# Eight groups of four heads and an opening of four heads, in a gated cross-attention block

## The chip, the cores and the metric

One core of one Trainium2 chip runs the whole kernel. The metric is the device time in microseconds (us) of one execution; of the kernel before three runs were taken: 957.37, 958.16 and 958.84, median 958.16.

## What is computed

The block has two halves, each with a gate `tanh(g)`. The first is a long convolution over 512 positions for 32 heads of 8 channels in 16 batches; the second is a feed-forward with 4-bit weights of 512 to 2 x 1408 to 512. Cut to what matters:

```python
kv  = einsum('bhil,bhjl->bijhl', k, v)
y   = causal_conv(kv, ssm_kernel)
out = einsum('bijhl,bhil->bjhl', y + kv * D, q)
x   = x + tanh(g_xattn) * out
gate, up = layernorm(x) @ dequant_fp4(gate_up)
h   = silu(gate) * up
y   = h @ dequant_fp4(down)
x   = x + tanh(g_ffn) * y / rms(y)
```

`k` and `v` are both the context, `q` is the normalised `x`. The rows of the feed-forward are (batch, channel) pairs, and its columns the 512 positions. Of one head there are 16 x 8 = 128 rows.

## The kernel before, in words

**A head** is 128 rows. Its attention goes through all engines. `stats` (DVE) takes the peak of the context and the moments of x; POOL makes scalars of them (`q_scalars`). PE turns the rows to columns (`turn_c`, `turn_q`, L490) and ScalarE (ACT) takes them over (`take_c`, `take_q`); from head 8 on the columns are loaded instead and scaled by POOL. POOL forms products of columns (`pairs`, L829), ACT their fp16 upper parts (`pairs_high`, L692), POOL the lower parts (`pairs_low`, L855). PE convolves them with a Toeplitz matrix of the taps in four output blocks n = 0 to 3 (`conv`, L544), DVE weighs each block by q (`weigh`, L986 to L994), and the terms are summed: by DVE (`sum_terms`, L1005), or for the first heads by PE with an identity (`gather`, L521, with `take_sums` on ACT behind it). PE turns the result back (`turn_out`, into `turn_a`), DVE adds it to x (`add_attention`, L1014 to L1023), POOL and ACT normalise, PE turns the rows (`turn_x`), and ACT and DVE split them into two fp16 parts (`x_high`, `x_low` at L1029). Since `turn_c` and `turn_out` share the bank `turn_a`, `turn_c` of the next head waits until `add_attention` has read it (`x1_ready`).

**A group** is the feed-forward of some heads together. The gate and up products have 22 tiles of 128 outputs, each in four steps k over 128 positions (`gate_up_step`, L565 and L567: two matmuls a step); between two steps ACT rescales the tile in its bank (`rescale`, L724). So a group has 88 steps, whatever its width. `silu` (ACT), `make_h` (DVE, L1038), `h_high` (ACT) and `h_low` (POOL) follow; three banks (`BANKS`) take tiles in turn, and a tile's first step waits until its bank has been read by `silu` or `make_h`. The down product of a head (`down`, L593 to L595, 33 matmuls) and the rest of its row (`square_y`, `y_scalars`, `finish`) follow one group later.

**Groups before:** nine of them, two of two heads (`SIZES`, L59: 256 columns a step) and seven of four (512 columns).

**Order.** No scheduler: a table `TICKS`, which every engine runs through in order, sets it. A gate step stands at one tick in four of a tile; a head's stages stand in a window of ticks (`WINDOWS`, L99), some 22 ticks wide, one group ahead of the head's own group. Before the table stands an opening, written out by hand on each engine, for heads 0 and 1. In the opening two banks pairs serve `conv` in turn (`conv_home`, L286); in the table there is one.

**Weights.** The 4-bit weights are unpacked by DVE: the gate and up weights in six batches (`gate_weights`, L1080, seven instructions a batch, the last batch half as wide), the down weights in three (`down_weights` at L1108 with `unpack`, at ticks 40, 56 and 72: `DOWN_AT`, L155). Before, all six gate batches and `split_scales` (five small instructions for the down weights' scales) stand in the opening.

## Time and profile before

| | |
|---|---|
| time, median of 3 runs | 958.16 us (957.37 to 958.84) |
| the profiled execution's own time | 957.33 us |
| its span | 955.5 us |
| PE busy | 856.6 us, 90% |
| VectorE (DVE) busy | 628.8 us, 66% |
| ScalarE (ACT) busy | 605.1 us, 63% |
| GpSimd (POOL) busy | 641.2 us, 67% |
| mean granted clock of PE | 0.978 |

The page gives busy shares of the whole span. The views used below cut the span at the first step of a group: a stretch from one group's first step to the next one's is called that group's stage, the stretch before the first group's the opening. In a view by stage each row is a stretch from A to B us, its length, and then the busy time of PE, PE's weight loads, DVE, ACT and POOL with their numbers of instructions, the granted share of PE's clock, the share of time that the DMA engines were busy, and GB/s. In a timeline each row is a start in us, a duration in us, the engine, the line of the kernel, the operation with its output and inputs, and in brackets the idle time of the engine before it with what ended it. PE's busy time is modelled and includes time at a lower clock.

### The profile page before, as it was taken

The page shows a single profiled execution, that of the slowest core. Times are in us where ns is not written, and L with a number is a line of the kernel's source. Part 1 is how long each engine was busy: PE and PEld are TensorE (multiplying, and loading weights), DVE is VectorE, ACT ScalarE, POOL GpSimd, SP SyncE. Part 2 cuts the span into 40 slices and gives each one's busy share as a digit, 9 for nine tenths or more (in the row PEclk, how much of TensorE's full clock was granted, in tenths as well). Part 3 has the DMA queues.
Part 4 walks back from the last instruction along what each step waited for, and adds up shares of the span by engine and source line. Part 5 has one row for each costly group of instructions (what it writes and reads, how often), then busy time and mean ns, then how long its engine had stood idle before and what let it go on. Part 6 is the DMA issues. An engine that isn't in the chain of part 4 may idle for free.

```text
span 955.5 us, 14357 instructions
## 1 busy us (share of the span) xinstructions
PE 856.6 (90%) x5026; PEld 494.9 (52%) x5026; DVE 628.8 (66%) x1265; ACT 605.1 (63%) x1044; POOL 641.2 (67%) x656
## 2 busy tenths in 40 slices
PE   2966757799899899999999999999999999999997
PEld 1854435566455455555555555555555555543343
DVE  6787887787776777767677777777767766521110
ACT  3235666666766766777667676666677666677740
POOL 6544435568888888888888788878887897122221
PEclk9987898999999999999999999999999999999999
DMA  5103101144443434443333343433344320000001
GB/s 168 50 25 90 34 12 34 34 80 91 90 80 89 89 80 90 90 91 90 70 79 84 63 77 91 88 88 87 90 90 89 90 69 12 12 12 12 22 13 43
DMA packets 80119, 64.16 MB, mean 67 GB/s; under 512 B 51312, under 2 KB 61168, under 8 KB 79920
## 3 DMA queue, kind: packets, MB, share of 16 engines
q1 hardware_dynamic: 79040, 61.06, 28.1%
q10 hardware_dynamic: 1008, 2.20, 0.7%
q8 instruction: 40, 0.66, 0.4%
q14 instruction: 31, 0.25, 0.1%
HBM read 54.71 MB, written 8.53 MB: 66 GB/s over the span
## 4 chain that ended last, share of the span: by engine, by line
PE 66%; DVE 13%; ACT 9%; issue 5%; POOL 5%; DMA 1%; ACTq 0%; POOLq 0%; DVEq 0%
PE conv L544 17%; PE gate_up L565 12%; PE gate_up L567 11%; PE y_sum L594 6%; PE y_sum L595 6%; PE y_sum L593 6%; ACT gate_up L724 3%; ACT pair_hi L692 3%; DVE o_cols L1005 2%; POOL pair L829 2%; DVE z L986 2%; PE turn_a L490 2%; DVE z L989 2%; PE turn_b L490 1%; PE gate_up L544 1%
## 5 line engine op out<-in xcount | busy, mean ns | idle before, releaser
L724 ACT ACTIVATE gate_up<-gate_up,step_scale 128x512 f32<-128x512 f32 (+1 forms) x594 | 356.1, 615 | 197.7 <-PE gate_up L567 193.9
L565 PE MATMUL gate_up<-xn_cols,w_gu 128*128 128x512 f16 (+1 forms) x792 | 283.2, 360 | 36.2 <-ACT gate_up L724 17.8
L567 PE MATMUL gate_up<-xn_cols,w_gu 128*128 128x512 f16 (+1 forms) x792 | 282.2, 359 | 0.0
L544 PE MATMUL conv<-pair_hi,t_in 128*128 128x288 f16 x1232 | 255.8, 290 | 20.5 <-DVE z L994 16.4
L1005 DVE TENSOR_REDUCE o_cols<-z 128x128 f32<-128x1280 f32 x120 | 178.3, 1486 | 3.0
L544 PEld LDWEIGHTS conv<-pair_hi,t_in 128*128 128x128 f16 x1232 | 120.6, 99 | 98.8 <-DVE z L994 23.3
L1038 DVE SCALAR_TENSOR_TENSOR silu_g<-gate_up,step_scale,silu_g 128x512 f32<-128x512 f32 (+1 forms) x99 | 68.2, 688 | 136.9 <-PE gate_up L567 135.0
L829 POOL TENSOR_TENSOR pair<-c_cols 128x1024 f32<-128x1024 f32 x64 | 144.2, 2253 | 20.6 <-ACT c_cols L676 17.1
L855 POOL TENSOR_TENSOR pair_lo<-pair,pair_hi 128x1152 f16<-128x1152 f32 x64 | 151.9, 2387 | 0.9 <-ACT pair_hi L692 0.7
L565 PEld LDWEIGHTS gate_up<-xn_cols,w_gu 128*128 128x128 f16 x792 | 78.0, 98 | 125.4 <-ACT gate_up L724 52.5
L986 DVE TENSOR_TENSOR z<-conv,q_cols 128x512 f32<-128x512 f32 x124 | 85.3, 688 | 81.1 <-PE conv L544 80.4
L544 PE MATMUL conv<-pair_lo,t_in 128*128 128x288 f16 x616 | 128.2, 290 | 0.0
L887 POOL TENSOR_TENSOR h_even<-silu_g,h_even 128x512 f16<-128x512 f32 (+1 forms) x55 | 58.4, 1061 | 88.1 <-ACT h_even L732 87.8
L567 PEld LDWEIGHTS gate_up<-xn_cols,w_gu 128*128 128x128 f16 x792 | 78.4, 99 | 48.0
L714 ACT ACTIVATE silu_g<-gate_up,step_scale 128x512 f32<-128x512 f32 (+1 forms) x99 | 63.6, 643 | 43.9 <-PE gate_up L567 40.4
L692 ACT ACTIVATE pair_hi<-pair 128x1152 f16<-128x1152 f32 x64 | 74.3, 1162 | 7.4 <-POOL pair L831 7.3
L544 PEld LDWEIGHTS conv<-pair_lo,t_in 128*128 128x128 f16 x616 | 61.2, 99 | 16.3
L887 POOL TENSOR_TENSOR h_odd<-silu_g,packed_gu 128x512 f16<-128x512 f32 x33 | 38.3, 1159 | 44.8 <-ACT packed_gu L732 44.5
L989 DVE TENSOR_TENSOR z<-conv,q_cols 128x384 f32<-128x384 f32 x124 | 68.1, 549 | 0.0
L593 PE MATMUL y_sum<-w_dn,h_even 128*128 128x512 f16 x165 | 62.5, 379 | 0.0
L594 PE MATMUL y_sum<-w_dn,h_even 128*128 128x512 f16 x165 | 62.5, 379 | 0.0
L595 PE MATMUL y_sum<-w_dn,h_even 128*128 128x512 f16 x165 | 62.5, 379 | 0.0
(148 smaller groups left out, 1180.7 us busy)
## 6 DMA issues: line engine op xcount, KB each, us to landing
c_cols<-ctx_columns SPq DMA_DIRECT2D x24, 384.0 KB, 4.9
q_cols<-x_columns SPq DMA_DIRECT2D x24, 384.0 KB, 6.0
c_in<-ctx SPq DMA_DIRECT2D x64, 128.0 KB
t_in<-toeplitz_taps SPq DMA_DIRECT2D x32, 256.0 KB, 6.1
out<-x SPq DMA_DIRECT2D x64, 128.0 KB
x_in<-x SPq DMA_DIRECT2D x62, 128.0 KB
col_factors<-factor_rows SPq DMA_DIRECT2D x12, 192.0 KB, 5.0
more_factors<-factor_rows SPq DMA_DIRECT2D x12, 192.0 KB, 5.1
```

What stands on the lines that cost most here:

```text
L544: mm = pe.matmul(conv_home(head, n)[:, half, 0:PAIRS], w, m[:, head % 2, 2 * b + half, :], start=(b == 0 and part == 0 and m is pair_hi), ...
L565: pe.matmul(bank, w, xn_cols[:, g % 2, 0, k, columns(g)], start=(k == 0), stop=False, skip_group_check=(k > 0))
L567: mm = pe.matmul(bank, w, xn_cols[:, g % 2, 1, k, columns(g)], start=False, stop=True, skip_group_check=(k > 0))
L593: pe.matmul(bank, h_at(g, 0, c, rows), w_dn[:, 0, c, :], start=(c == 0), stop=False)
L594: pe.matmul(bank, h_at(g, 0, c, rows), w_dn[:, 1, c, :], start=False, stop=False)
L595: mm = pe.matmul(bank, h_at(g, 1, c, rows), w_dn[:, 0, c, :], start=False, stop=(c == IC - 1))
L692: act.activation(pair_hi[:, head % 2, 4 * n:4 * n + 4, :], pair32[:, 4 * n:4 * n + 4, :], ACT.Copy).then_inc(pairs_hi, 1)
L724: act.activation(bank, bank, ACT.Copy, scale=step_scale[:, k, up * IC + u:up * IC + u + 1]).then_inc(step_scaled, 1)
L829: pool.tensor_tensor(pair32[:, g, 0:4 * HALF].rearrange("p g (d c) -> p g d c", d=4), spread(first, 0, 4), spread(first, 8, 4), ALU.mult). ...
L855: pool.tensor_tensor(pair_lo[:, head % 2, g, :], pair32[:, g, :], pair_hi[:, head % 2, g, :], ALU.subtract).then_inc(pairs_lo, 1)
L986: dve.tensor_tensor(spread(first[:, :, 0:HALF], 2 * (HALF + 8), 4), spread(y, HALF, 4), spread(ql, 0, 4), ALU.mult).then_inc(z_filled, 1)
L1005: dve.tensor_reduce(o_cols[:, head % 2, n, :].rearrange("p (g c) -> p g c", g=2), z[:, n % 2].rearrange("p g (s c) w -> p g c s w", s=SLOT ...
```

## The change

All eight groups have four heads, so the two narrow groups become one wide one, and 88 steps go. The opening holds four heads instead of two: heads 2 and 3 are written into it on every engine, with the two bank pairs for `conv` and with PE's `gather` in place of DVE's sum. Batches 0 to 3 of the gate weights stay in the opening, batch 2 and 3 now each at the head of a loop over heads 2 and 3; batch 4 moves to tick -4, batch 5 and `split_scales` to ticks 6 and 8 of the first group. The packed down weights are loaded by SP at tick 8 into the place of the packed gate weights, instead of by ACT early on; their unpacking stays at ticks 40, 56 and 72, which are now ticks of a group of four heads' width with four heads' windows beside it. The window of head 4 begins ten ticks before the first group's first step.

```diff
-SIZES = [2, 2] + [QUAD] * ((HEADS - QUAD) // QUAD)
-GROUPS = len(SIZES)
-FIRST_HEAD = [sum(SIZES[:g]) for g in range(GROUPS + 1)]
-GROUP_OF = [g for g in range(GROUPS) for _ in range(SIZES[g])]
+GROUPS = HEADS // QUAD
 X1_SLOTS = 9
 
-EARLY = 2
+
+OPEN = QUAD
+EARLY = OPEN
...
-WINDOWS = [None, None, 0, 34] + [GROUP_TICKS * (2 + n // QUAD) - 10 - (QUAD - n % QUAD) * HEAD_TICKS
-                                 for n in range(HEADS - QUAD)]
-WINDOWS.append(WINDOWS[-1] + HEAD_TICKS)
+WINDOWS = [GROUP_TICKS * (n // QUAD) - 10 - (QUAD - n % QUAD) * HEAD_TICKS for n in range(HEADS + 1)]
...
-for _n in range(2, HEADS + 1):
-    _wide = WINDOWS[_n + 1] - WINDOWS[_n] if _n < HEADS else HEAD_TICKS
+for _n in range(OPEN, HEADS + 1):
     _stages = (WINDOW + (TURNING if _n + 1 < TURNED else LOADING)
                + (LOADING_AHEAD if _n + 2 >= TURNED else []))
     for _at, _stage, _shift, *_rest in sorted(_stages, key=lambda stage: stage[0]):
         _own = _n + _shift
-        if _own < EARLY and _stage == "sum":
-            _stage = "gather"
-        if _own < HEADS and (_shift >= 0 or _n > 2):
-            place(WINDOWS[_n] + _at * _wide // HEAD_TICKS, _stage, _own, *_rest)
+        if _own < HEADS:
+            place(WINDOWS[_n] + _at, _stage, _own, *_rest)
...
-place(0, "store_scales")
-place(8, "spread_scales")
+place(-4, "unpack_gate", 4)
+place(6, "unpack_gate", 5)
+place(8, "split_scales")
+place(8, "load_down")
+place(8, "store_scales")
+place(16, "spread_scales")
...
-        spare = even_words[:, GW:2 * GW]
-        sizes = [spare[:, 0:VW], spare[:, DN:2 * DN]]
-        signs = [spare[:, VW:2 * VW], spare[:, VW + DN:VW + 2 * DN]]
-        unpacked = spare[:, 2 * VW:2 * VW + 4 * DN]
-        packed_dn = spare[:, 2 * VW + 4 * DN:2 * VW + 4 * DN + DW]
+
+        gate_size, gate_sign = x1[:, X1_SLOTS - 2, :].bitcast(I32), x1[:, X1_SLOTS - 1, :].bitcast(I32)
+        packed_dn = packed_gu[:, 0:DW]
+        sizes = [packed_gu[:, DW + n * DN:DW + (n + 1) * DN] for n in (0, 1)]
+        signs = [packed_gu[:, DW + n * DN:DW + (n + 1) * DN] for n in (2, 3)]
+        unpacked = packed_gu[:, DW + 4 * DN:DW + 8 * DN]
...
-            return conv_banks[n % 2 if head < 2 else 0]
+            return conv_banks[n % 2 if head < OPEN else 0]
...
+            def load_down():
+                sp.wait_ge(w_scaled, len(GATE_BATCHES))
+                sp.dma_start(packed_dn, dn_packed).then_inc(dn_loaded, 16)
...
+            for head in range(2, OPEN):
+                conv(head, 0, 0)
+                conv(head, 1, 0)
+                conv(head, 1, 1)
+                turn_out(head - 1)
+                turn_c(head + 1)
+                gather(head, 0)
+                for b in range(3):
+                    conv(head, 2, b)
+                turn_x(head - 1)
+                gather(head, 1)
+                for b in range(LB):
+                    conv(head, 3, b)
+                turn_q(head + 1)
+                gather(head, 2)
+                gather(head, 3)
+            turn_out(OPEN - 1)
...
-            act.dma_start(packed_dn, dn_packed).then_inc(dn_loaded, 16)
...
+            for head in range(1, OPEN):
+                scale_rows(head + 1)
+                make_q(head + 1)
+                take_sums(head, 0)
+                normalise(head - 1)
+                take_sums(head, 1)
+                take_c(head + 1)
+                x_high(head - 1)
+                pairs_high(head + 1, 0)
+                take_sums(head, 2)
+                take_q(head + 1)
+                take_sums(head, 3)
+                pairs_high(head + 1, 1)
...
-            norm_scalars(0)
-            q_scalars(2)
-            attention_factor(2)
-            pairs(2, 0)
-            pairs(2, 1)
-            pairs_low(2, 0)
-            norm_scalars(1)
-            pairs_low(2, 1)
-            q_scalars(3)
-            attention_factor(3)
-            for tick in range(LAST_TICK):
+            for head in range(2, OPEN + 1):
+                norm_scalars(head - 2)
+                q_scalars(head)
+                attention_factor(head)
+                pairs(head, 0)
+                pairs(head, 1)
+                pairs_low(head, 0)
+                pairs_low(head, 1)
+            q_scalars(OPEN + 1)
+            attention_factor(OPEN + 1)
...
-            gate_weights(2)
             weigh(1, 2)
             dve.wait_ge(w_small, 5)
             dve.tensor_scalar(col(NORM_D), col(REC_D), 2.0 ** 14, None, ALU.mult).then_inc(w_small, 1)
             dve.tensor_scalar(col(H_S), col(REC_W), col(REC_W), 2.0 ** -18, ALU.mult, ALU.mult).then_inc(w_small, 1)
             dve.tensor_scalar(col(INV), col(REC_W), col(REC_W), col(REC_D), ALU.mult, ALU.mult).then_inc(w_small, 1)
+            stats(3)
             x_low(0)
             weigh(1, 3)
             dve.wait_ge(w_small, 8)
             dve.tensor_scalar(col(INV2), col(INV), 2.0 ** -10, None, ALU.mult).then_inc(w_small, 1)
             dve.tensor_scalar(step_scale[:, LB - 1, IC:GU], gate_s[:, LB - 1, IC:GU], col(H_S), None,
                               ALU.mult).then_inc(step_ready, 1)
-            gate_weights(3)
-            add_attention(1)
             dve.wait_ge(w_small, 9)
             dve.tensor_scalar(col(EPS3), col(INV2), col(INV2), RMS_EPS, ALU.mult, ALU.mult).then_inc(w_small, 1)
-            gate_weights(4)
-            x_low(1)
-            stats(3)
-            gate_weights(5)
-            split_scales()
             dve.wait_ge(w_small, 10)
-            for tick in range(LAST_TICK):
+            for head in range(2, OPEN):
+                gate_weights(head)
+                weigh(head, 0)
+                add_attention(head - 1)
+                weigh(head, 1)
+                stats(head + 2)
+                weigh(head, 2)
+                x_low(head - 1)
+                weigh(head, 3)
...
+                    elif stage == "unpack_gate":
+                        gate_weights(*what)
+                    elif stage == "split_scales":
+                        split_scales()
```

On **DVE in the opening, behind head 1's last weigh** (`step_scale` at L1229; the seven instructions of a gate batch from L1089 to L1106; `add_attention` from L1014), before:

```order
L1228 TENSOR_SCALAR const<-const 128x1
L1229 TENSOR_SCALAR step_scale<-gate_s,const 128x11
L1089 TENSOR_SCALAR packed_gu<-packed_gu 64x512
L1091 TENSOR_SCALAR h_even<-packed_gu 128x512
L1092 TENSOR_SCALAR h_even<-packed_gu 128x512
L1095 TENSOR_TENSOR h_even<-h_even 128x512
L1100 TENSOR_SCALAR w_gu<-h_even 128x4x128 x2
L1106 TENSOR_SCALAR w_gu<-w_gu 128x4x512
L1014 SCALAR_TENSOR_TENSOR x<-turn_a,head_small,x_in 128x512
```

and with the change (the same lines are L1237, L1097 to L1114 and L1022; `weigh` is L994 to L1002, and the spare rows of x1 take the half-unpacked words):

```order
L1237 TENSOR_SCALAR step_scale<-gate_s,const 128x11
L1240 TENSOR_SCALAR const<-const 128x1
L1097 TENSOR_SCALAR packed_gu<-packed_gu 64x512
L1099 TENSOR_SCALAR x<-packed_gu 128x512
L1100 TENSOR_SCALAR x<-packed_gu 128x512
L1103 TENSOR_TENSOR x<-x 128x512
L1108 TENSOR_SCALAR w_gu<-x 128x4x128 x2
L1114 TENSOR_SCALAR w_gu<-w_gu 128x4x512
L994 TENSOR_TENSOR z<-conv,q_cols 128x2x4x64
L997 TENSOR_TENSOR z<-conv,q_cols 128x2x192
L1002 TENSOR_TENSOR z<-conv,q_cols 128x2x64
L1022 SCALAR_TENSOR_TENSOR x<-turn_a,head_small,x_in 128x512
```

Here the batch before `add_attention` of head 1 is batch 3 before, batch 2 now, and head 2's first weigh stands between batch and add.

On **POOL in the opening**, from the end of head 2's pairs (L831) on, with the low parts at L855 and `norm_scalars` at L879 and L881, before:

```order
L831 TENSOR_TENSOR pair<-c_cols 128x4x32
L855 TENSOR_TENSOR pair_lo<-pair,pair_hi 128x1152
L879 TENSOR_TENSOR head_small<-head_small,const 128x1
L881 TENSOR_TENSOR head_small<-head_small 128x1
L855 TENSOR_TENSOR pair_lo<-pair,pair_hi 128x1152
```

and with the change (the same lines are L839, L863, L887 and L889; `q_scalars` is L869 to L874):

```order
L839 TENSOR_TENSOR pair<-c_cols 128x4x32
L863 TENSOR_TENSOR pair_lo<-pair,pair_hi 128x1152 x2
L887 TENSOR_TENSOR head_small<-head_small,const 128x1
L889 TENSOR_TENSOR head_small<-head_small 128x1
L869 TENSOR_TENSOR head_small<-head_small,const 128x1
L872 TENSOR_TENSOR head_small<-head_small 128x1
L874 TENSOR_TENSOR head_small<-head_small 128x1
L881 TENSOR_TENSOR head_small<-head_small,tap_factor 128x1
```

The norm scalars, which wait for `add_attention` of head 1, no longer stand between the two low parts.

On **DVE ahead of a group's first step**, from head 4's second weigh to `x_low` of head 3 (L1029), for which the group's first step waits, before:

```order
L986 TENSOR_TENSOR z<-conv,q_cols 128x2x4x64
L989 TENSOR_TENSOR z<-conv,q_cols 128x2x192
L994 TENSOR_TENSOR z<-conv,q_cols 128x2x64
L1005 TENSOR_REDUCE o_cols<-z 128x128
L1038 SCALAR_TENSOR_TENSOR silu_g<-gate_up,step_scale,silu_g 128x256
L1029 TENSOR_TENSOR xn_cols<-turn_b,xn_cols 128x4x128
```

and with the change (`sum_terms` is L1013, `x_low` L1037):

```order
L994 TENSOR_TENSOR z<-conv,q_cols 128x2x4x64
L997 TENSOR_TENSOR z<-conv,q_cols 128x2x192
L1002 TENSOR_TENSOR z<-conv,q_cols 128x2x64
L1097 TENSOR_SCALAR packed_gu<-packed_gu 64x512
L1099 TENSOR_SCALAR x<-packed_gu 128x512
L1100 TENSOR_SCALAR x<-packed_gu 128x512
L1103 TENSOR_TENSOR x<-x 128x512
L1108 TENSOR_SCALAR w_gu<-x 128x4x128 x2
L1114 TENSOR_SCALAR w_gu<-w_gu 128x4x512
L1013 TENSOR_REDUCE o_cols<-z 128x128
L1037 TENSOR_TENSOR xn_cols<-turn_b,xn_cols 128x4x128
```

The group is the second narrow one before and the first wide one now; a whole gate batch stands between the weigh and `x_low`, and there is no `make_h`, since no group runs yet.

## Rows read from the trace of the kernel before

**Rows 1.** The profile page, busy us and share of the span of PE.

```profile
PE 856.6 (90%) x5026; PEld 494.9 (52%) x5026; DVE 628.8 (66%) x1265; ACT 605.1 (63%) x1044; POOL 641.2 (67%) x656
```

**Rows 2.** Busy time by stage: stretch in us, its length, each engine's busy time, clock.

```profile
core 0: us, PE busy (x) PEld busy (x) DVE busy (x) ACT busy (x) POOL busy (x), PEclk, DMA share, GB/s
0.00:72.35 72.35, 43.86 (x313) 36.25 (x313) 57.33 (x132) 21.96 (x39) 39.55 (x39) 0.94 0.27 80
72.35:153.53 81.18, 54.85 (x362) 36.54 (x363) 65.31 (x154) 48.65 (x110) 34.62 (x43) 0.85 0.18 45
153.53:242.41 88.88, 74.31 (x534) 51.34 (x535) 68.36 (x144) 58.64 (x125) 64.14 (x68) 0.98 0.30 61
242.41:339.83 97.42, 87.46 (x514) 49.39 (x515) 71.75 (x143) 67.79 (x109) 82.68 (x81) 1.00 0.41 86
339.83:442.04 102.21, 100.39 (x581) 56.71 (x581) 71.94 (x143) 70.52 (x113) 85.09 (x86) 1.00 0.39 82
```

**Rows 3.** Timeline of the opening: start us, duration, engine, line, operation (wait before it).

```profile
39.59 0.41 PE L544 MATMUL conv<-pair_hi,t_in 128*128 128x288 f16 x2
...
42.14 0.68 DVE L986 TENSOR_TENSOR z<-conv,q_cols 128x512 f32<-128x512 f32 x1
...
43.40 0.74 DVE L1014 SCALAR_TENSOR_TENSOR x<-turn_a,head_small,x_in 128x512 f32<-128x512 f32 x1
...
44.24 0.63 PE L490 MATMUL turn_a<-ident,c_in 128*128 128x128 f32 x4 [1.57 <-issue]
...
49.96 2.21 PE L521 MATMUL y_sum<-z,ident 128*128 128x128 f32 x18
...
52.38 0.59 ACT L675 ACTIVATE c_cols<-turn_a 128x512 f32<-128x512 f32 x1
...
58.67 2.56 POOL L855 TENSOR_TENSOR pair_lo<-pair,pair_hi 128x1152 f16<-128x1152 f32 x1
```

**Rows 4.** Timeline of the opening, two gate batches on DVE, POOL beside the first.

```profile
14.30 0.53 DVE L1089 TENSOR_SCALAR packed_gu<-packed_gu 64x512 int32<-64x512 int32 x1
...
14.86 2.35 DVE L1091 TENSOR_SCALAR h_even<-packed_gu 128x512 int32<-128x512 int32 x1
...
17.48 2.55 POOL L855 TENSOR_TENSOR pair_lo<-pair,pair_hi 128x1152 f16<-128x1152 f32 x1
...
17.84 2.74 DVE L1095 TENSOR_TENSOR h_even<-h_even 128x512 int32<-128x512 int32 x1
...
22.02 0.68 DVE L986 TENSOR_TENSOR z<-conv,q_cols 128x512 f32<-128x512 f32 x1
...
47.05 0.42 DVE L1089 TENSOR_SCALAR packed_gu<-packed_gu 64x512 int32<-64x512 int32 x1
...
50.45 0.69 DVE L986 TENSOR_TENSOR z<-conv,q_cols 128x512 f32<-128x512 f32 x1
```

**Rows 5.** Timeline: the instruction ahead of gate batch 3; the first of five scale instructions.

```profile
56.55 1.78 DVE L1229 TENSOR_SCALAR step_scale<-gate_s,const 128x11 f32<-128x11 f32 x1
...
76.49 0.24 DVE L1136 TENSOR_SCALAR scale_parts<-scales,const 128x44 f32<-128x44 f16 x1
```

**Rows 6.** Timeline, end of the first narrow group: add_attention of head 3, next group's first step.

```profile
141.58 0.74 DVE L1014 SCALAR_TENSOR_TENSOR x<-turn_a,head_small,x_in 128x512 f32<-128x512 f32 x1
...
153.53 0.28 PE L565 MATMUL gate_up<-xn_cols,w_gu 128*128 128x256 f16 x1
```

**Rows 7.** Busy time in the three down batches and behind two of them.

```profile
107.32:112.00 4.68, 1.70 (x14) 1.41 (x14) 4.64 (x13) 1.13 (x3) 0.00 (x0) 0.91 0.24 63
120.46:127.58 7.12, 4.03 (x28) 2.42 (x28) 7.09 (x13) 4.99 (x9) 2.98 (x2) 1.00 0.00 0
127.58:130.00 2.42, 0.40 (x4) 0.40 (x5) 1.87 (x3) 0.51 (x2) 0.02 (x1) 1.00 0.00 0
135.76:141.18 5.42, 2.24 (x18) 1.76 (x18) 5.26 (x18) 0.90 (x2) 0.00 (x0) 1.00 0.01 3
141.18:145.00 3.82, 1.08 (x5) 0.54 (x6) 3.72 (x11) 2.55 (x6) 1.41 (x3) 0.59 0.00 0
```

79 lines of the change are left out of this document (30 added, 49 removed).

## Prediction, made before the changed kernel was run

> **What bounds the kernel now.** I read the busy shares first, then a table of busy time by stage, then the timeline of the opening and of the unpacking. Over the whole span TensorE (PE) is 90% busy [rows 1], which is the average of two different regimes. From 339.83 us on a group of four heads takes 102.2 us with PE busy 100.4 of them [rows 2]; the seven wide groups behind the start are PE's, and the change leaves each of them as it is. Before that PE is the engine that waits: 28.5 us of the opening's 72.35, 26.3 of the first narrow group's 81.18, 14.6 of the second's 88.88 [rows 2]. VectorE (DVE) is the busier engine there (65.3 of 81.18 in the first narrow group). So the change is decided in the first 340 us, and I compare one point: the end of the group that holds heads 4 to 7. Before, that group is the third, it starts at 242.41 and ends at 339.83 [rows 2]; behind it the work is the same in both kernels. The profiled execution took 957.33 us, 1.83 over its span and 0.83 below the median of 958.16; a difference worked out on its rows is put on the median.
>
> **The opening, four heads instead of two.** In the opening one head follows another by a chain: conv of head 1 starts at 39.59, its second sum on PE ends at 52.17 (49.96 and 2.21), then ScalarE (ACT) takes the next head's columns at 52.38, POOL forms two sets of pairs and the first low part, which ends at 61.23 (58.67 and 2.56) [rows 3]. That is 12.6 and 9.1, 21.6 us a head. After the change head 2's conv can therefore start at 61.2, head 3's at 82.9, head 4's at 104.5. PE has the sums of heads 2 and 3 too, which DVE did before; they lie inside the 12.6.
>
> The gate batches stand in this chain. The change puts batch 2 and batch 3 on DVE ahead of a head's first weigh and of add_attention of the head before it, and PE's turn_c of the next head waits for that add (turn_a is free only then). A batch takes 3.4 us where POOL does nothing (47.05 to 50.45), and 7.7 us where POOL is at its pairs (14.30 to 22.02): the instruction at L1091 takes 2.35 and that at L1095 2.74, where the one ahead of them takes 0.42 or 0.53, and beside them POOL's low part takes 2.55 [rows 4]. In the new order POOL's two low parts follow each other without the norm scalars between them, so I take 7.7. Batch 2 starts where batch 3 starts now, behind the step-scale instruction that ends at 58.3 (56.55 and 1.78) [rows 5], and ends at 66.0; a weigh (1.26, from 42.14 to 43.40) and the add's first instruction (0.74) [rows 3] bring x1_ready to 68.0. PE reaches turn_c 3.1 us after conv's start (39.59 to 44.24 less its wait of 1.57) [rows 3], at 64.3. It waits 3.7, of which 1.6 are already in the 12.6: 2.2 more. For head 3 the batch starts some 2 us earlier against the head, since the step-scale instruction's 1.78 is gone; the same sum leaves 0.3. Head 4's conv starts at 107.0.
>
> From add_attention of head 3 to the next group's first step it takes 11.95 us now (141.58 to 153.53) [rows 6]; the change puts batch 4 between, 3.4 to 7.7, and I take the middle, 5.6, because POOL has one head's pairs there and then waits. **First wide step: 124.6.** Bounds: 119.9 with no delay and three clear batches; 133.9 if each batch meets three POOL instructions instead of two (10.1 us each). SP's loads of heads 5 and 6 wait for turn_c and are issued some 20 us ahead of their use; the down weights' load leaves ACT's queue for SP's, where it waits for the last gate batch with load_taps(6) behind it; that load is wanted only some 20 ticks later, so I cost these at nothing. If SP stood longer, head 6's conv would be late next.
>
> **The first group, four heads wide.** It runs 88 steps of 512 columns with heads 4 to 7, no down product, and 20 us of unpacking. The nearest stage is the third group: 97.42 us with two heads' down products, where the next has four and takes 102.21 [rows 2]. So a down product is worth 2.4 us there, and without any the stage would take 92.6. It turns heads by PE instead of loading them, five more turns of 0.63 [rows 3], 3.2: **95.8** without unpacking. The second narrow group's 88.88 (with half the columns and two downs) stands below it, 97.42 above.
>
> The unpacking is three down batches of 4.7, 7.1 and 5.4 us [rows 7], half a gate batch, 1.7, and five small instructions from 0.24 [rows 5], 1.2: 20.1 us of DVE. In these batches PE was busy 1.70, 4.03 and 2.24 us of their 17.2 [rows 7], so it lost 9.3, 54%. Behind two of them it stood another 4.8 of 6.2 us (127.58 to 130.00 and 141.18 to 145.00) until DVE had made up, 81% in all. I take 68%, the middle: a wide step gives PE twice the columns to run under a batch, but the same three banks. That is 13.7, and **the group takes 109.5**. Bounds: 95.8, if all 20.1 fall into DVE's idle time (20.5 us in the second narrow group [rows 2]); 128.5, if they count in full and each meets POOL as gate batch 0 did (32.7 us, worked out below).
>
> **The group of heads 4 to 7** now carries four down products instead of two: 102.2 instead of 97.4, 4.8 us more. The two narrow groups with all their waits, 170.1 us, are what is removed.
>
> **Sum.** 124.6 + 109.5 + 102.2 = 336.3, against 339.8: 3.5 us less, 953.8 by the profiled execution, 954.6 on the median.
>
> **A rule beside the row.** The rows show DVE's SBUF-to-SBUF instructions standing for about the length of one POOL instruction, and two of a batch's seven doing so [rows 4]. The Trainium skill, "SBUF — State Buffer", section "Who interferes with whom", says that VectorE and GpSimd share a pair of ports as an exclusive lock, so that whichever starts second blocks for the whole of the other's instruction. The trace agrees in kind: 2.35 us at L1091 beside a POOL instruction. Taken to its end, as an estimate from that page's rule, all seven could wait, some 20 us a batch, and three such batches in the opening would put the time near 994; by the row it is 954.6.
>
> **Rivals.**
> - **Hidden unpacking (0.15).** DVE was idle 20.5 of 88.9 us in the second narrow group [rows 2], and all unpacking falls there. First step at 122, group of 97: 18.6 us less, 939.6. For it: the new group has PE work of some 78 us (87.5 of the third group, 12.9 less for two downs, 3.2 more for turns), so PE does not fill 97. Against it: PE busy less than half of each batch [rows 7].
> - **No gain (0.23).** The narrow groups cost little of their own: their steps ran beside the heads, and the heads' pace is what stays. With the 81% the group takes 112.1, the first step comes at 125.5: 339.8, no change, 958. For it: with half the columns PE was idle 14.6 us beside four heads [rows 2].
> - **The lock, slower (0.22).** POOL is busy 64.1 of 88.9 us beside four heads but 34.6 of 81.2 beside two [rows 2], so the unpacking meets it more often: 4.3 us more for each of three down batches (7.7 against 3.4), 2.1 for the half batch, less the 2.4 that the second batch of 7.1 has of it already. At 32.7 us and 68% the group takes 118.0, with the first step at 127.5: 7.9 us more, 966.1. It decides when first step and group together pass 237.6. The Trainium skill's section named above is the rule behind this; the price is from the rows.
> - **The clock, slower (0.08).** The granted clock was 0.85 over the first narrow group and 0.59 behind a batch [rows 2, 7], where PE had stood. At 0.85 the levels of 2.4 and 1.2 GHz stand 70 to 30, so of 110 us 33 run at half; that loses 16 us of PE's work, half of it in waits: 8 more, net 4.5 more, 962.7. Against it: 0.98 with four heads.
>
> **Numbers.** The forecast (a gain of 2 to 8 us) has 0.32, the rest as above. A measurement of this kernel can tell about 0.2%, 1.9 us. Faster by more: 0.32 + 0.15 = 0.47; within: 0.23; slower: 0.22 + 0.08 = 0.30. The range, 943 to 967, leaves out most of the hidden case and the far end of the lock's (a group near 128.5). The cases between -8 and +8 us hold most of it.
>
> **What would show it.** Right: head 4's first weigh near 108 and the first wide step near 125; gate batches 2 and 3 of 7 us or more with a POOL instruction beside a long L1099 or L1103 of the new kernel; a first group near 109 with PE idle behind each unpacking; the second group near 102; everything behind it as before. Wrong: a first step before 118 (the chain of 21.6 us is shorter than one head shows), a first group under 100 (unpacking is hidden) or over 118 (the lock), or a change in the groups from the third on, which the sum holds fixed.

## The result and the profile after

The changed kernel took **976.88 us** (median of four runs, 974.98 to 978.67), the kernel before 957.76 beside it: a ratio of 1.0199, with a 95% interval of 1.0186 to 1.0212. It is slower by 19 us where the prediction had a gain of 3.5, and lies outside the range. The profiled execution took 976.45 us with a span of 974.6.

The page's line of busy times, which answers to [rows 1], shows that TensorE (PE) is as busy as before, 90%, of a longer span:

```profile
PE 874.4 (90%) x4994; PEld 504.3 (52%) x4994; DVE 640.9 (66%) x1246; ACT 591.7 (61%) x964; POOL 640.5 (66%) x645
```

PE was busy 17.8 us more with fewer matmuls recorded (4994 for 5026), part of them at a lower clock. Where that is, the table of busy time by stage says in its column of the granted clock; it answers to [rows 2], with the same columns. The first row is the opening of four heads, the second the first wide group, the third the group of heads 4 to 7, the fourth the one behind it.

```profile
0.00:130.47 130.47, 88.83 (x643) 76.11 (x643) 96.75 (x214) 38.46 (x70) 71.14 (x75) 0.92 0.19 58
130.47:256.85 126.38, 89.15 (x468) 49.92 (x469) 105.52 (x194) 74.97 (x120) 64.76 (x60) 0.84 0.28 55
256.85:359.05 102.20, 100.38 (x581) 56.80 (x581) 71.94 (x143) 70.47 (x113) 85.00 (x86) 1.00 0.39 82
359.05:461.19 102.14, 100.32 (x581) 56.87 (x581) 72.69 (x144) 70.35 (x113) 84.52 (x85) 1.00 0.39 85
```

The point of comparison, the end of the group of heads 4 to 7, comes at 359.05 instead of 339.83, 19.2 us later, and that is the whole difference. Three terms stood in the sum: the first step at 124.6 came at 130.47 (5.9 too late), the first group of 109.5 took 126.38 (16.9 too long), the group of heads 4 to 7 took 102.20 where 102.2 was forecast. In the first group VectorE (DVE) was busy 105.52 of 126.38 us and PE 89.15, at a granted clock of 0.84.

**In the opening** the timeline of gate batch 3 answers to [rows 4]; DVE, POOL and PE of the changed kernel:

```profile
81.41 2.26 POOL L837 TENSOR_TENSOR pair<-c_cols 128x1024 f32<-128x1024 f32 x1
81.98 1.98 DVE L1097 TENSOR_SCALAR packed_gu<-packed_gu 64x512 int32<-64x512 int32 x1
...
84.23 2.55 POOL L863 TENSOR_TENSOR pair_lo<-pair,pair_hi 128x1152 f16<-128x1152 f32 x1
84.48 2.59 DVE L1100 TENSOR_SCALAR x<-packed_gu 128x512 int32<-128x512 int32 x1
...
87.08 2.37 POOL L863 TENSOR_TENSOR pair_lo<-pair,pair_hi 128x1152 f16<-128x1152 f32 x1 [0.29 <-ACT pair_hi L702]
87.10 2.90 DVE L1103 TENSOR_TENSOR x<-x 128x512 int32<-128x512 int32 x1
...
92.70 0.74 DVE L1022 SCALAR_TENSOR_TENSOR x<-turn_a,head_small,x_in 128x512 f32<-128x512 f32 x1
...
93.54 1.09 PE L485 MATMUL turn_a<-ident,c_in 128*128 128x128 f32 x4 [3.81 <-issue]
```

Three of the batch's instructions stand, each beside one of POOL's: 1.98, 2.59 and 2.90 us. The batch began at 81.98 and the next weigh at 91.44, 9.46 us for the 3.4 of a clear batch. The add follows at 92.70, and PE, which waited 3.81 us for it, turns the next head's columns only then. Batch 2 took 7.6 us (59.10 to 66.70) and its add stood at 67.96: the working had 7.7 and 68.0. The table of busy time in PE's stretches right behind the two waits shows a second price; each is, but for one or two matmuls, four turns and the 18 matmuls of one sum:

```profile
68.81:72.86 4.05, 4.05 (x24) 4.01 (x25) 3.95 (x16) 0.80 (x1) 1.77 (x6) 0.64 0.18 58
93.54:98.47 4.93, 4.93 (x23) 4.80 (x24) 4.25 (x17) 0.81 (x1) 1.77 (x6) 0.50 0.27 67
```

The granted clock there was 0.64 and 0.50, the lower level of 1.2 GHz for most of the first and all of the second. At full clock the same four turns and sum take 2.84 (0.63 and 2.21 in [rows 3]); so 1.2 and 2.1 us were lost behind the waits.

**In the first group** the down batches answer to [rows 7]. Busy time in the three blocks (a block here is a batch from its first instruction to DVE's next other one):

```profile
178.62:190.67 12.05, 5.29 (x32) 2.85 (x30) 12.02 (x14) 6.65 (x12) 8.75 (x6) 0.88 0.43 74
206.62:211.31 4.69, 0.92 (x4) 0.11 (x2) 4.66 (x15) 2.76 (x5) 1.04 (x2) 1.00 0.00 0
226.38:238.21 11.83, 4.87 (x30) 2.56 (x27) 11.67 (x18) 5.04 (x9) 7.21 (x5) 0.89 0.38 104
```

4.68, 7.12 and 5.42 us before; 12.05, 4.69 and 11.83 now. POOL was busy 8.75 and 7.21 us of the two long ones and 1.04 of the short one. The timeline of the first block shows how:

```profile
180.03 2.79 DVE L1075 TENSOR_TENSOR packed_gu<-packed_gu 128x256 int32<-128x256 int32 x2
180.19 2.35 POOL L837 TENSOR_TENSOR pair<-c_cols 128x1024 f32<-128x1024 f32 x1 [0.84 <-ACT c_cols L686]
...
182.74 5.62 DVE L1081 TENSOR_SCALAR packed_gu<-packed_gu 128x256 int32<-128x256 int32 x4
183.09 2.28 POOL L837 TENSOR_TENSOR pair<-c_cols 128x1024 f32<-128x1024 f32 x1
...
185.80 2.41 POOL L863 TENSOR_TENSOR pair_lo<-pair,pair_hi 128x1152 f16<-128x1152 f32 x1
...
190.67 1.48 DVE L1013 TENSOR_REDUCE o_cols<-z 128x128 f32<-128x1280 f32 x1
...
194.06 0.66 PE L539 MATMUL conv<-pair_hi,t_in 128*128 128x288 f16 x2 [10.15 <-DVE z L1002]
```

Four small DVE instructions took 5.62 us, and POOL's pairs and low part ran through the same time at little more than their usual length. Behind the block DVE owed a sum, an `x_low` and a weigh, and PE waited 10.15 us for that weigh. The third block has the like: PE's turn at 241.22 had waited 9.98 us.

### The profile page after: what moved, and what is told of

Read it like the earlier page. It is cut to its first block, busy times and chain, and to the rows that moved or that the text cites. A ratio compares the mean times of both kernels' runs of the same rounds, so it can differ in the third digit from the quotient of the medians.

```text
span 974.6 us, 14165 instructions
## 1 busy us (share of the span) xinstructions
PE 874.4 (90%) x4994; PEld 504.3 (52%) x4994; DVE 640.9 (66%) x1246; ACT 591.7 (61%) x964; POOL 640.5 (66%) x645
## 2 busy tenths in 40 slices
DMA packets 80117, 64.14 MB, mean 66 GB/s; under 512 B 51312, under 2 KB 61168, under 8 KB 79920
## 4 chain that ended last, share of the span: by engine, by line
PE 70%; DVE 12%; ACT 7%; issue 5%; POOL 4%; DMA 1%; ACTq 0%; POOLq 0%; DVEq 0%
PE conv L539 18%; PE gate_up L560 12%; PE gate_up L562 11%; PE y_sum L589 6%; PE y_sum L590 6%; PE y_sum L588 6%; PE y_sum L516 3%; ACT gate_up L734 3%; ACT pair_hi L702 2%; POOL pair L837 2%; PE turn_a L485 2%; DVE o_cols L1013 2%; DVE z L994 1%; PE gate_up L539 1%; PE turn_b L485 1%
## 5 line engine op out<-in xcount | busy, mean ns | idle before, releaser
L734 ACT ACTIVATE gate_up<-gate_up,step_scale 128x512 f32<-128x512 f32 x528 | 342.7, 663 | 204.3 <-PE gate_up L562 201.7
L560 PE MATMUL gate_up<-xn_cols,w_gu 128*128 128x512 f16 x704 | 271.1, 385 | 22.5 <-ACT gate_up L734 13.9
L539 PE MATMUL conv<-pair_hi,t_in 128*128 128x288 f16 x1184 | 246.3, 292 | 27.3 <-DVE z L1002 20.8
L562 PE MATMUL gate_up<-xn_cols,w_gu 128*128 128x512 f16 x704 | 270.2, 384 | 0.0
L539 PEld LDWEIGHTS conv<-pair_hi,t_in 128*128 128x128 f16 x1184 | 117.0, 100 | 113.5 <-DVE z L1002 26.4
L1013 DVE TENSOR_REDUCE o_cols<-z 128x128 f32<-128x1280 f32 x112 | 166.3, 1485 | 2.8
L863 POOL TENSOR_TENSOR pair_lo<-pair,pair_hi 128x1152 f16<-128x1152 f32 x64 | 151.8, 2385 | 8.1 <-ACT pair_hi L702 8.0
L1046 DVE SCALAR_TENSOR_TENSOR silu_g<-gate_up,step_scale,silu_g 128x512 f32<-128x512 f32 x88 | 65.8, 748 | 130.9 <-PE gate_up L562 130.9
L994 DVE TENSOR_TENSOR z<-conv,q_cols 128x512 f32<-128x512 f32 x120 | 82.5, 687 | 83.9 <-PE conv L539 83.5
L560 PEld LDWEIGHTS gate_up<-xn_cols,w_gu 128*128 128x128 f16 x704 | 69.5, 99 | 104.9 <-ACT gate_up L734 41.7
L895 POOL TENSOR_TENSOR h_even<-silu_g,h_even 128x512 f16<-128x512 f32 x44 | 51.2, 1163 | 77.5 <-ACT h_even L742 77.2
L562 PEld LDWEIGHTS gate_up<-xn_cols,w_gu 128*128 128x128 f16 x704 | 69.6, 99 | 49.5 <-issue 1.4
L895 POOL TENSOR_TENSOR h_odd<-silu_g,packed_gu 128x512 f16<-128x512 f32 x44 | 51.0, 1159 | 63.7 <-ACT packed_gu L742 63.3
L724 ACT ACTIVATE silu_g<-gate_up,step_scale 128x512 f32<-128x512 f32 x88 | 60.8, 690 | 45.7 <-PE gate_up L562 42.3
L588 PE MATMUL y_sum<-w_dn,h_even 128*128 128x512 f16 x176 | 66.7, 379 | 0.0
L589 PE MATMUL y_sum<-w_dn,h_even 128*128 128x512 f16 x176 | 66.7, 379 | 0.0
L590 PE MATMUL y_sum<-w_dn,h_even 128*128 128x512 f16 x176 | 66.7, 379 | 0.0
```

The lines of the kernel that those rows point to most:

```text
L539: mm = pe.matmul(conv_home(head, n)[:, half, 0:PAIRS], w, m[:, head % 2, 2 * b + half, :], start=(b == 0 and part == 0 and m is pair_hi), ...
L560: pe.matmul(bank, w, xn_cols[:, g % 2, 0, k, :], start=(k == 0), stop=False, skip_group_check=(k > 0))
L562: mm = pe.matmul(bank, w, xn_cols[:, g % 2, 1, k, :], start=False, stop=True, skip_group_check=(k > 0))
L588: pe.matmul(bank, h_at(g, 0, c, rows), w_dn[:, 0, c, :], start=(c == 0), stop=False)
L589: pe.matmul(bank, h_at(g, 0, c, rows), w_dn[:, 1, c, :], start=False, stop=False)
L590: mm = pe.matmul(bank, h_at(g, 1, c, rows), w_dn[:, 0, c, :], start=False, stop=(c == IC - 1))
```

## The experiments

The first question was what the first group would be without the down batches, and whether their length or their place makes the 16.9 us. The theory: POOL's work inside a block lengthens it, and DVE's late weighs are paid in full. Its rivals: the place ahead of a weigh is what costs; the low clock carries a part; the steps' own pace is slower than forecast. The ratios below are to the kernel before, run beside each.

### Without the down batches

```diff
 for _tick, _batch in DOWN_AT.items():
-    place(_tick, "unpack_down", _batch)
+    pass
...
-                sp.dma_start(packed_dn, dn_packed).then_inc(dn_loaded, 16)
+                sp.dma_start(filled, again).then_inc(dn_loaded, 16)
...
```

> Leaves out the unpacking of the down weights on VectorE (three batches, 12.1, 4.7 and 11.8 us in the changed kernel's trace); a DMA fills their tile with other values, so the down product is not the reference's. If the first wide group is 95.8 us long without its unpacking, as the prediction had it, and the unpacking is paid for at 0.85 of its length, the group goes from 126.4 to 102 us (126.4 - 0.85 x 28.6), the time to about 953. If the group itself is longer than thought (PE turning heads with 512 columns a step and no down product), it stays above 110. By the clock theory the granted clock of the group rises from 0.84 to 0.95 or more.

Measured: 947.78 us (one run). The first group's row:

```profile
129.69:228.22 98.53, 80.68 (x468) 45.53 (x468) 77.33 (x154) 74.97 (x120) 63.79 (x60) 0.96 0.43 97
```

98.53 us, with the half gate batch (6.46) and the five small scale instructions (1.1) still in it. 28.57 us of blocks left out made the group 27.85 shorter: 97% of them was paid, where the prediction had 68%. At that share the group without any unpacking would take some 91 us; 95.8 was forecast. PE's pace in the steps is therefore not what is slow, and most of the low clock went with the blocks (0.96 for 0.84). PE's busy time fell too, from 89.15 to 80.68 us with the same 468 matmuls: 8.5 us of its work in the changed kernel are owed to the lower clock that came with the blocks, and the 97% contain what of these is paid.

### The down batches at POOL's quiet ticks

```diff
-DOWN_AT = {40: 0, 56: 1, 72: 2}
+DOWN_AT = {34: 0, 56: 1, 78: 2}
```

> Down batches at ticks 34, 56 and 78, each right behind an add_attention, where POOL has no pairs, instead of 40, 56 and 72. Lock theory (a batch is long because POOL's pairs and low parts stand against its instructions): all three batches near 4.7 us, as the one at tick 56 is; 14.4 us less of unpacking, 12 less of time at a share of 0.85; group 114, time about 965. Rival (the batches' place on VectorE counts, not POOL): batches of 10 us or more at other places too, group 126, time 977.

Measured: 966.34 us, ratio 1.0086 (1.0058 to 1.0115). The group and two of the blocks:

```profile
128.55:245.85 117.30, 87.21 (x468) 48.51 (x469) 92.96 (x194) 75.23 (x120) 65.54 (x62) 0.88 0.29 60
169.29:173.98 4.69, 2.55 (x8) 0.81 (x6) 4.66 (x14) 3.27 (x5) 1.04 (x2) 0.81 0.00 0
...
227.70:233.99 6.29, 0.00 (x0) 0.00 (x0) 6.14 (x18) 2.39 (x4) 2.08 (x3) 0.88 0.00 0
```

The same instructions, six ticks away, take 4.69 and 6.29 us for 12.05 and 11.83. The blocks are 12.9 us shorter, the group 9.1. The 15.67 us that remain still cost 18.8 against the group without them, so they are not hidden at all; that is why the group missed the 114 that was expected. The rival, a long batch at any place, fell.

### The gate batch behind the add in the opening

```diff
             for head in range(2, OPEN):
-                gate_weights(head)
                 weigh(head, 0)
                 add_attention(head - 1)
                 weigh(head, 1)
+                gate_weights(head)
```

> In the opening's loop over heads 2 and 3 the gate batch goes behind weigh(head, 1) instead of ahead of weigh(head, 0), so that add_attention and with it turn_c of the next head no longer wait for it. If the batch in the chain is what makes the opening 5.9 us longer than forecast, the first wide step comes at about 124 instead of 130.5, and the time falls by 6 to 971. If VectorE's sum of work sets the opening's pace, the first step stays at 129 to 131.

Measured: 967.53 us, ratio 1.0104 (1.0073 to 1.0135). Batches 2 and 3 took 3.39 us each, since POOL has only a few small instructions there while it waits for the next columns, and the first step came at 120.23, 10.2 us earlier than in the changed kernel, where 6 had been expected. PE's wait ahead of the two turns of columns is 0.96 us instead of 4.0 and 3.8:

```profile
65.34 0.63 PE L485 MATMUL turn_a<-ident,c_in 128*128 128x128 f32 x4 [0.96 <-issue]
...
86.14 0.63 PE L485 MATMUL turn_a<-ident,c_in 128*128 128x128 f32 x4 [0.96 <-issue]
```

From head to head it now takes 20.8 and 21.1 us (POOL's first low part at 59.1, 79.9 and 101.0), where it took 24.9 and 25.8 (59.29, 84.23, 110.0); the prediction's 21.6 for a head without a batch was nearly right.

### The last gate batches at tick 12

```diff
-place(-4, "unpack_gate", 4)
-place(6, "unpack_gate", 5)
-place(8, "split_scales")
-place(8, "load_down")
-place(8, "store_scales")
-place(16, "spread_scales")
+place(12, "unpack_gate", 4)
+place(12, "unpack_gate", 5)
+place(12, "split_scales")
+place(14, "load_down")
+place(14, "store_scales")
+place(18, "spread_scales")
```

> Gate batches 4 and 5 and split_scales go to tick 12, behind add_attention(4), where POOL has no pairs; before, batch 4 stood ahead of the first wide step (7.6 us) and batch 5 at tick 6 (6.5 us). The first step comes 7 us sooner, at 123; the batches there take 3.4 and 1.7 us instead of 7.6 and 6.5. Lock theory: first step and group together fall by 9 us, time 968. Rival (moved, not saved): the group grows by what the first step gains, time 977.

Measured: 973.21 us, ratio 1.0161 (1.0133 to 1.0190). Both batches together took 5.77 us instead of 7.61 and 6.46, and the first step came at 122.99; but the group grew to 131.39, so that only 2.5 of the 8.3 us came through. The rival, moved and not saved, was mostly right by these rows; the medians lie between the two, 3.7 us below the changed kernel. PE's wait behind the block, in this run and then in the changed kernel behind batch 5 at tick 6:

```profile
143.40 0.66 PE L539 MATMUL conv<-pair_hi,t_in 128*128 128x288 f16 x2 [7.45 <-DVE z L1002]
```

```profile
143.66 1.08 PE L485 MATMUL turn_a<-ident,o_cols 128*128 128x128 f32 x4 [2.63 <-DVE o_cols L1013]
```

At tick 12 the block stands right behind `add_attention` of head 4 and right ahead of `weigh(5, 0)`, for which PE then waits. So a quiet POOL is one condition, and the place another.

### The three edits together

The diff is that of the last three runs.

> The three edits of the earlier runs together: in the opening the batch stands behind the add and the second weigh; gate batches 4 and 5 stand at tick 12; the down batches stand at ticks 34, 56 and 78. Theory (blocks are paid one by one, so the edits add): first wide step 120.2 less the 6 to 7 us of batch 4 that left the opening, so about 113.5; first group 117.3 plus the 5.0 us by which the late gate batches made it longer, so about 122; behind it the 720.0 us of the changed kernel; total about 955.5. Rival (the edits repair the same waits of TensorE twice): first step about 118 and group about 124, total 962 or more.

Measured: 954.15 us, ratio 0.9946 (0.9928 to 0.9965): faster than the kernel before by 0.5%, with no work left out. The first step came at 117.39 (in the profiled execution gate batch 0 took 9.82 us, some 2 more than in the others), the group took 119.04. The total is as the theory of adding had it (955.5) and below the rival's 962; of its parts the first step came later than expected (113.5) and the group was shorter (122).

### Every block behind a head's fourth sum

```diff
-DOWN_AT = {34: 0, 56: 1, 78: 2}
+DOWN_AT = {31: 0, 54: 1, 75: 2}
...
-place(12, "unpack_gate", 4)
-place(12, "unpack_gate", 5)
-place(12, "split_scales")
-place(14, "load_down")
-place(14, "store_scales")
-place(18, "spread_scales")
+place(9, "unpack_gate", 4)
+place(9, "unpack_gate", 5)
+place(9, "split_scales")
+place(10, "load_down")
+place(10, "store_scales")
+place(16, "spread_scales")
```

> As the run with all three edits, but every block of the first group stands behind the fourth sum of a head (ticks 9, 31, 54 and 75), where TensorE has seven ticks of steps before it needs VectorE's next weigh, and where POOL is not at its pairs. Theory (a block costs what it takes beyond the cover that TensorE has at its place, so a quiet place is not enough by itself): first step about 113.5, blocks 4.7, 4.7 and 6.3, group about 110, total 943 to 947. Rival (only the sharing with POOL counts, the place does not): group as in the run with all three edits, about 122, total about 955.

Measured: **953.13 us**, ratio 0.9942 (0.9927 to 0.9956), the lowest median of the kernels that leave no work out, though its interval and that of the run before overlap. The blocks were as expected (4.68, 5.52, 6.59), but the group was not 110 us. It took what it had taken in the run before, 119.08 for 119.04, as the rival said:

```profile
114.36:233.44 119.08, 87.57 (x471) 48.83 (x468) 93.19 (x201) 75.27 (x120) 69.53 (x65) 0.89 0.30 61
155.82:160.50 4.68, 4.45 (x18) 2.41 (x18) 4.65 (x14) 1.20 (x2) 0.00 (x0) 0.64 0.00 0
```

The theory of the seven ticks of cover fell. PE was busy 4.45 of the block's 4.68 us, part of it at the lower clock (0.64), and yet the block was paid. The timeline behind it shows by what chain: the add stands directly behind the block on DVE, without a wait, the next weigh behind the add, and PE's conv waits for the weigh.

```profile
156.05 0.88 PE L485 MATMUL turn_a<-ident,o_cols 128*128 128x128 f32 x4 [2.19 <-DVE o_cols L1013]
...
160.50 0.74 DVE L1022 SCALAR_TENSOR_TENSOR x<-turn_a,head_small,x_in 128x512 f32<-128x512 f32 x1
...
162.41 0.68 DVE L994 TENSOR_TENSOR z<-conv,q_cols 128x512 f32<-128x512 f32 x1
...
163.81 0.42 PE L539 MATMUL conv<-pair_hi,t_in 128*128 128x288 f16 x2 [2.51 <-DVE z L1002]
```

PE's turn ends at 156.93, and the add could have begun there; it began 3.6 us later. Behind the third block it was a step that waited, 4.60 us for `make_h`. And the same timeline, ten microseconds earlier, shows where DVE did have time:

```profile
145.25 1.49 DVE L1013 TENSOR_REDUCE o_cols<-z 128x128 f32<-128x1280 f32 x1
147.82 4.72 POOL L863 TENSOR_TENSOR pair_lo<-pair,pair_hi 128x1152 f16<-128x1152 f32 x2
152.37 0.75 DVE L1046 SCALAR_TENSOR_TENSOR silu_g<-gate_up,step_scale,silu_g 128x512 f32<-128x512 f32 x1 [5.63 <-PE gate_up L562]
```

Behind a head's third sum DVE waits 3 to 5.6 us, and that is when POOL makes its low parts. This gave a new theory, tested below: DVE's idle time and POOL's lie at different ticks, so that a whole batch finds no place that is free of both prices.

### The waits filled with matmuls

```diff
+                if tick in (47, 76):
+                    pe.wait_ge(o_ready, EARLY * LB)
+                    for _ in range(22):
+                        pe.matmul(y_sum[:, :], w_gu[:, 0, 0:P], xn_cols[:, 0, 0, 0, :], start=True, stop=True)
```

> The changed kernel, with 22 further matmuls of 512 columns at ticks 47 and 76 of TensorE's order, where it waited about 10 us each time behind the first and the third down block; their result is not used. Theory (VectorE's chain through the blocks sets the group; the clock only follows): waits shorter by as much as the fillers take, first group unchanged at 125.5 to 127.5, total 975 to 979. Rival (the low clock behind the waits carries a part of the 16.9 us): granted clock of the group 0.90 or more instead of 0.84 and the group 3 us or more shorter, total 973 or less.

Measured: 977.0 us (one run). The group's row:

```profile
131.94:257.46 125.52, 96.51 (x513) 53.16 (x513) 105.44 (x194) 75.03 (x120) 64.75 (x60) 0.88 0.29 56
```

PE was busy 7.4 us more, and the group took 125.52 for 126.38. The fillers made the two waits shorter (10.15 to 5.48 us, 9.98 to 5.37), and the time did not follow: a busy PE in the wait saves nothing. The rival is not settled by this. The clock of the group rose to 0.88 only, short of its 0.90, and it rose inside the waits: right behind them it was 0.54 (194.72 to 198.94) and 0.50 (241.82 to 246.28) in this run, 0.54 (194.06 to 198.33) and 0.55 (241.22 to 246.28) in the changed kernel. Without the two fillers of 4.91 us each PE's busy time is still 86.7, 6.0 above that of the run without down batches. What these slow matmuls cost the group, at most the 8.5 us named there by PE's busy time, no run separates.

### POOL's work taken out of the blocks

```diff
+                if head in (7, 8):
+                    pool.tensor_tensor(pair32[:, g, 0:8], c_cols[:, g, 0:8], c_cols[:, g, 8:16],
+                                       ALU.mult).then_inc(pairs_ready, 1)
...
+                cols = slice(0, 8 if head in (7, 8) else PAIRS)
...
```

> The changed kernel with the blocks where they were; for heads 7 and 8 POOL's products of pairs and their low parts are made for 8 columns of each row instead of 288, so a part of the convolution's operands of these two heads is stale: that work is left out. Theory (POOL's work inside a block is what lengthens it): the first down block falls from 12.05 to 5.5 us or less, the third from 11.82 to 7 to 10 (h_low and the scaling of q are still there), the group from 126.4 to 115 to 119, total 966 to 970. Rival (the place ahead of the weigh is what costs, POOL is by the way): blocks as long as before or the group within 2 us of 126.4, total 975 or more.

Measured: 966.46 us (one run). The group, the first and the third block:

```profile
130.26:246.57 116.31, 86.36 (x468) 48.27 (x468) 96.43 (x194) 74.94 (x120) 48.67 (x60) 0.89 0.35 60
177.59:183.09 5.50, 5.29 (x33) 2.85 (x30) 5.46 (x13) 5.13 (x10) 1.99 (x5) 1.00 0.81 32
218.56:227.92 9.36, 4.87 (x30) 2.56 (x27) 9.20 (x18) 5.04 (x9) 5.97 (x4) 0.98 0.51 132
```

Nothing moved on DVE, and the blocks fell from 12.05 and 11.83 to 5.50 and 9.36, 9.0 us together; the group fell by 10.1. POOL inside the block is what lengthened it. (The edit takes 16 us of POOL's work out of the whole group; what such a cut is worth by itself was measured only with the blocks elsewhere, in the last run below: 1.1 us.) The third keeps 5.97 us of POOL (h_low and the scaling of q) and so most of its length.

### Place and POOL, each with and without the other

The last three runs make a square with the run behind the fourth sums. The first puts the down batches into DVE's idle time, over POOL's low parts:

```diff
-DOWN_AT = {31: 0, 54: 1, 75: 2}
+DOWN_AT = {25: 0, 47: 1, 69: 2}
```

> As the run with the blocks behind the fourth sums, but the three down batches stand at ticks 25, 47 and 69, behind the third sum of a head, where VectorE waited 5.63, 3.60 and 3.02 us for TensorE in that run while POOL made the low parts of the pairs. Theory (VectorE's idle times lie over POOL's work, so a block there is lengthened by about what it saves): down blocks of 7 to 10 us instead of 4.7 to 6.6, first group 116 to 124, total 950 to 958. Rival (idle time of VectorE hides a block, POOL or not): group 106 to 111, total 940 to 945.

Measured: 957.72 us, ratio 0.9995 (0.9985 to 1.0005). The group and the three blocks:

```profile
115.91:239.02 123.11, 85.84 (x470) 48.24 (x468) 106.19 (x201) 75.01 (x120) 64.27 (x61) 0.87 0.28 57
148.13:158.13 10.00, 5.41 (x34) 3.30 (x34) 9.96 (x13) 6.45 (x11) 6.06 (x4) 0.96 0.14 26
178.83:188.75 9.92, 5.25 (x31) 2.53 (x28) 9.88 (x14) 6.49 (x12) 5.78 (x3) 0.97 0.62 132
208.11:217.79 9.68, 2.66 (x18) 1.37 (x15) 9.52 (x17) 2.23 (x3) 4.61 (x2) 0.88 0.61 109
```

The second is the same with POOL's pairs and low parts of heads 6 to 8 made small:

```diff
+                if head in (6, 7, 8):
+                    pool.tensor_tensor(pair32[:, g, 0:8], c_cols[:, g, 0:8], c_cols[:, g, 8:16],
+                                       ALU.mult).then_inc(pairs_ready, 1)
...
+                cols = slice(0, 8 if head in (6, 7, 8) else PAIRS)
...
```

> As the run with the down batches in VectorE's idle times, with POOL's products of pairs and their low parts made for 8 columns of each row instead of 288 for heads 6, 7 and 8; a part of the convolution's operands of these three heads is stale: that work is left out. Theory (both conditions are needed: VectorE idle and POOL quiet): down blocks 4.7 to 6.5 us and mostly hidden, the group 6 us or more shorter than in the run of the same small pairs with the blocks behind the sums. Rival (VectorE's idle time is not what counts): the two groups within 2 us of each other.

Measured: 944.31 us (one run), and its rows:

```profile
114.66:223.80 109.14, 83.38 (x471) 47.19 (x468) 92.64 (x201) 74.77 (x120) 39.23 (x60) 0.92 0.36 64
146.34:152.06 5.72, 4.59 (x31) 3.11 (x32) 4.87 (x14) 5.72 (x10) 1.22 (x3) 1.00 0.00 0
172.64:178.33 5.69, 5.03 (x31) 2.53 (x28) 5.66 (x14) 5.69 (x11) 1.64 (x2) 1.00 0.54 117
197.12:202.58 5.46, 2.48 (x18) 1.46 (x15) 5.30 (x18) 1.54 (x3) 0.30 (x1) 1.00 0.48 106
```

The third is the control: the same small pairs, blocks behind the fourth sums.

> As the run with the blocks behind the fourth sums, with the same small pairs for heads 6, 7 and 8 (that work is left out): the control for the run before. Theory: the blocks there were met by little of POOL's work, so they stay at 4.7, 4.7 to 5.5 and 6.3 to 6.6 us, and the group loses at most 4 us against 119.1, by what POOL's pairs themselves held up. Rival (POOL's pairs bound the group, not VectorE's blocks): group 10 us or more shorter, 109 or less.

Measured: 953.78 us (one run), and its group:

```profile
116.25:234.24 117.99, 86.49 (x470) 48.42 (x468) 92.42 (x201) 75.46 (x120) 41.62 (x64) 0.87 0.32 60
```

So the group is 119.08 (behind the sums, POOL as it is), 117.99 (behind the sums, POOL small), 123.11 (idle time, POOL as it is), 109.14 (idle time, POOL small). Small pairs alone are worth 1.1 us, the idle ticks alone lose 4.0, both together gain 9.9. For the group's length both conditions are needed, as the theory had it. But idle time of DVE hides about as much with POOL as without it. With POOL as it is, the blocks are 12.8 us longer at the idle ticks (29.60 for 16.79) and the group only 4.0, so 8.8 us are hidden; with small pairs the blocks are 0.9 longer and the group 8.9 shorter, 9.7 hidden. POOL takes the gain back by making the blocks longer: 12.7 us in the blocks (29.60 for 16.87) and 14.0 in the group.

The share of the down blocks that is paid, over all runs, is worked out as the group's length less a group without them, by the sum of the blocks. Without them it is 98.53 for the runs with gate batch 5 at tick 6; for the runs with both gate batches in the group it is an estimate, 98.53 and the 5.0 us by which the run at tick 12 was longer than the changed kernel, 103.5. Neither base was measured with small pairs.

| run | down blocks | group | paid | share |
|---|---|---|---|---|
| changed kernel | 28.57 | 126.38 | 27.9 | 0.97 |
| small pairs, blocks unmoved | 19.55 | 116.31 | 17.8 | 0.91 |
| quiet ticks | 15.67 | 117.30 | 18.8 | 1.20 |
| three edits | 15.68 | 119.04 | 15.5 | 0.99 |
| behind the sums | 16.79 | 119.08 | 15.6 | 0.93 |
| behind the sums, small pairs | 15.98 | 117.99 | 14.5 | 0.90 |
| idle time | 29.60 | 123.11 | 19.6 | 0.66 |
| idle time, small pairs | 16.87 | 109.14 | 5.6 | 0.33 |

The shares are good to some 0.2, those on the estimated base above all: the same down blocks at the same ticks have 1.20 in one row (quiet ticks) and 0.99 in another (three edits).

## Why the prediction was wrong

**The failed step is the unpacking in the first group**, "20.1 us of DVE" times "68%". Both factors missed. The length was 36.1 us: 28.57 for the three down batches, 6.46 for the half gate batch (1.7 in the sum), 1.1 for the small instructions. I took the batches' durations from narrow groups, where POOL had been busy 0.00, 2.98 and 0.00 us beside them [rows 7], for ticks at which, in a wide group, POOL makes the pairs and low parts of the next head (first block) or works at the low parts, h_low and the scaling of q (third). The share was 0.97, against 0.68: the middle that I took between PE's loss inside a block and behind it rested on the thought that a wide step gives PE more to run under it. PE did run, but what is paid is the chain of weigh, conv and weigh through DVE (and of `make_h` and step), which a block delays whether PE has steps beside it or not. The 0.97 also holds what the lower clock behind the waits cost, 8.5 us of PE's time at most, for which the sum had no term. The 95.8 without unpacking was too high by about 4.5 us (some 91 by the run without down batches). Of the 16.9 us, the length is 10.9 (16.0 by 0.68), the share 10.5 (0.29 by 36.1), and the base takes 4.5 back; the base is worked out with that share, so this is a reckoning and not three measurements.

**The second missed step is gate batch 3 in the opening.** Batch 2's working came out, 7.6 for 7.7 us and the add at 67.96 for 68.0. For head 3 "the same sum leaves 0.3"; but the batch began 4.9 us ahead of head 3's conv (81.98 to 86.93) where batch 2 began 2.9 ahead (59.10 to 62.00), so that it met three POOL instructions and not two, and took 9.46. That case stood in the bounds alone. The slow clock behind each wait (1.2 and 2.1 us) had no term. Head 4's first weigh came at 114.70 and not near 108. From there on the sum came out by luck: from add_attention of head 3 to the first step it took 17.7 us (112.78 to 130.47), and 11.95 and 5.6 had been forecast, but batch 4 by itself took 7.6 and the rest 10.1, two misses that cancel.

**What held.** The group of heads 4 to 7 took 102.20 us with its four down products, and everything behind it stayed. That the load of the down weights on SP costs nothing also held as far as the waits show: no block waited for it.

**The rivals.** The lock had the mechanism and nearly the length (32.7 us for 36.1), but the same 68%, so its 118.0 for the group and 966.1 in all were too small; its condition, first step and group over 237.6, was met with 256.85. The end that came nearest was the bound of 128.5, "if they count in full and each meets POOL as gate batch 0 did", though the second down batch met little of POOL and took 4.69, and a base 4.5 lower outweighed a length 3.4 greater. The chance of 0.22 was too low: the rows to raise it were there, since POOL is busy 64.14 us of a stage beside four heads and 34.62 beside two [rows 2], and the length of two of the three blocks was read from rows in which POOL was not there [rows 7]. Hidden unpacking was wrong by the same chain, and so was no gain, whose 81% of 20.1 us left the group at 112.1. The clock fell as that rival had it, to 0.84 over the group. It is not the main cause there, since it accounts for at most 8.5 of the 27.9 us; what part of them it has stays open, and in the opening it is part of what a wait costs. Of a gate batch's seven instructions three stood in the longest, not all seven, so the estimate of 994 was far off.

**What stays open.** The slow clock behind the waits was lifted by itself in no run, so its part of the cost is not known. Whether a block at the quiet ticks costs more than its length (1.20) or just its length (0.99) is open too, since the two runs differ. With idle DVE and small pairs a third of the blocks is still paid. Pieces of a batch, spread over several ticks, were not tried.

## What to carry to other kernels

A block of work that is moved must be priced at its new place: read which instructions of the other engine will run beside it there, and take the duration from a row where they do. Idle time of an engine hid some 9 us of the moved work here, but beside a busy partner engine the work grew by more than that; so both must be free at the same ticks. Here the two kinds of free time excluded each other, and the whole gain of the wider groups (0.6% in the best placing) hung on choosing between them. How busy the matmul engine was inside a block told nothing of whether the block was paid; the chain behind the block did.
